# Loads moved between queues and a new order table in an eight-core graph-attention kernel

## What was changed

Four things are changed. The odd tiles of graph 0's x, and the constants `cols` and `beta`, are fetched on ScalarE's queue; before, x was on SyncE's queue and the constants on GpSimd's. The bias rows (1920 KB) are fetched after graph 0's spills and not before them. Every slot of the order table and the lags are new. The sets that share pieces between engines are new: GpSimd makes seven masks (before: one), multiplies ten diagonal blocks (before: eight, seven of them of graph 1), adds five of the final sums (before: three); VectorE makes the high part of five layer weights (before: two) and copies 18 units of probabilities (before: 15). The last slots of the table (`en`, `fo`) have large numbers, which set an order only.

```diff
-put("co", 0, -21.9)
-put("la", 0, -39.3, -34.7, -34.7, -28.6, 44.9, 47, 51.3, 54.9, 69, 71.6, 72.8, 74.3, 89.7, 91.2, 91.2, 95.1)
-put("lb", 0, -31.3, -30.9, -23.9, -23.9, 46.5, 49.5, 51.6, 56.3, 72, 72.8, 72.8, 77.2, 90.7, 91.7, 96.4, 98.2)
-put("h1", 0, -18.9, -18.9, -17.7, -16)
-put("wm", 0, -21.8, -19.7)
-put("wm", 0, 0.9, 9.7, 18.4, 21.8, 32.6, 32.8, first=3)
-put("wr", 0, -7.9, -4.3)
-put("qk", 0, -13.6, -13.6, -3.9, -0.5, 8.3, 10.6)
-put("wv", 0, -13.4)
-put("mk", 0, -9.7, -3.7, -1.6, 8.9)
-put("v", 0, -8.4, -7.3, -7.3, -7.3)
-put("wl", 0, -5.3, 3.2, 3.2, 11.2, 27.9, 30.7, first=3)
-put("la", 1, 1.8, 6.4, 10.1, 10.2, 90.6, 95.5, 100.6, 117.5, 138.3, 141.8, 145.7, 148.1, 176.3, 184, 188.5,
-    193.6)
-put("lb", 1, 5.5, 14, 14.8, 14.8, 91.9, 96.8, 112, 119.6, 141.3, 144.8, 148.6, 149.2, 177.4, 184.8, 194.4, 195.1)
-put("h1", 1, 13.1, 17.1, 17.1, 18)
-put("v", 1, 51.2, 51.2, 51.2, 53.2)
-put("mk", 1, 44.9, 47.4, 49.3, 52)
-put("qk", 1, 20, 24.3, 29.4, 33, 46.9, 48.8)
+put("co", 0, -78.4)
+put("la", 0, -146.4, -118.2, -118, -76.2, 44.8, 45, 51.7, 54.9, 69.2, 70.8, 72.3, 75.3, 90.2, 91.6, 94.9, 100.5)
+put("lb", 0, -67.2, -67.2, -54.5, -25.9, 45.2, 48.6, 52.6, 55.3, 69.5, 73.2, 74, 76.5, 91.6, 91.9, 96.7, 109.9)
+put("h1", 0, -53.1, -44.9, -23.4, -21.3)
+put("wm", 0, -61, -42.9)
+put("wm", 0, 3.1, 9.6, 16.3, 19.9, 29.1, 29.6, first=3)
+put("wr", 0, -17.3, -12.1)
+put("qk", 0, -21.1, -16.4, -3.6, 4.2, 8.4, 11.1)
+put("wv", 0, -58.6)
+put("mk", 0, -19.3, -18.9, -1.7, 2.6)
+put("v", 0, -11.1, -11.1, -1.7, 0.7)
+put("wl", 0, -68.2, -2.4, 5.2, 15.1, 21.1, 24.4, first=3)
+put("la", 1, -7.8, -7.3, -5.2, 5.6, 90.9, 95.7, 99.5, 117.5, 139.7, 144.2, 145.1, 157.6, 179.9, 183.3, 194.8,
+    215.8)
+put("lb", 1, 0, 0.1, 4.4, 8.7, 93.2, 97, 108.3, 118.9, 140.4, 146.3, 147.4, 157.8, 183.6, 186.5, 216.6, 222.2)
+put("h1", 1, 16.5, 17.2, 17.2, 19)
+put("v", 1, 49.3, 51.1, 52.4, 53.3)
+put("mk", 1, 45.9, 49.5, 49.5, 49.5)
+put("qk", 1, 20.5, 24.7, 29.1, 33.2, 44.1, 45.6)
...
 LAGS = {
-    "act": {"h1": 0.8, "qk": 1, "pv": 0.8, "xt": 0.6, "pr": 1.4, "wt": 0.6, "wm": 0.2, "ex": -0.7},
-    "dve": {"h1": 0.4, "qk": 0.9, "v": 0.4, "pv": 1.5, "ot": 0.6,
-            "xt": 0.1, "u": 0.6, "pr": 0.3, "wt": 0.6, "cx": 0.6, "ex": -0.3},
-    "pool": {"ot": 0.9, "pr": 1.8, "wt": 1.1, "wm": -1.1},
+    "act": {"h1": 0.5, "qk": 1.7, "pv": 1.1, "xt": 0.8, "pr": 1.8, "wt": 0.7, "wm": -0.2, "ex": -0},
+    "dve": {"h1": 0.7, "qk": 1.9, "v": 0.6, "pv": 8.2, "ot": 0.4,
+            "xt": 0.4, "u": -0, "pr": 0.3, "wt": 0.3, "cx": 0.7, "ex": 0.7},
+    "pool": {"ot": 0, "pr": -0.6, "wt": 0.7, "wm": 0.8},
 }
...
-VECTOR_TAKES = [{1, 9, 17, 20, 21, 29, 31, 33, 37, 40, 41}, {17, 28, 35, 47}]
-ACT_DIVIDES = {(1, 0), (1, 1), (1, 2), (1, 4), (1, 5), (1, 6), (1, 7)}
-POOL_BLOCKS = {(0, 7), (1, 1), (1, 2), (1, 3), (1, 4), (1, 5), (1, 6), (1, 7)}
-POOL_MASKS = {(1, 2)}
-POOL_SUMS = {(0, 1), (1, 0), (1, 1)}
-VECTOR_HIGH = {(0, 0), (0, 2)}
+VECTOR_TAKES = [{1, 9, 10, 17, 22, 27, 31, 32, 37, 40, 41}, {10, 12, 18, 19, 20, 26, 36}]
+ACT_DIVIDES = {(1, 0), (1, 1), (1, 2), (1, 3), (1, 4), (1, 5), (1, 6)}
+POOL_BLOCKS = {(0, 0), (0, 1), (0, 2), (0, 3), (0, 4), (0, 5), (0, 6), (1, 2), (1, 6), (1, 7)}
+POOL_MASKS = {(0, 0), (0, 1), (0, 2), (0, 3), (1, 1), (1, 2), (1, 3)}
+POOL_SUMS = {(0, 0), (0, 1), (0, 3), (1, 0), (1, 1)}
+VECTOR_HIGH = {(0, 1), (0, 2), (0, 3), (0, 4), (0, 5)}
...
@@ ScalarE, ahead of its slots
+            for t in range(1, T, 2):
+                nc.scalar.dma_start(x_res[:, 0, t, :], by_tile(x, 0)[:, t, :]).then_inc(x_loaded[t], 16)
+            nc.scalar.dma_start(col_t[:, :, :], cols).then_inc(const_dma, 16)
+            nc.scalar.dma_start(beta_t[:, 0:1], beta).then_inc(const_dma, 16)
@@ GpSimd, ahead of its slots
-            nc.gpsimd.dma_start(col_t[:, :, :], cols).then_inc(const_dma, 16)
-            nc.gpsimd.dma_start(beta_t[:, 0:1], beta).then_inc(const_dma, 16)
@@ SyncE
-            for t in range(T):
+            for t in range(0, T, 2):
                 sp_q.dma_start(x_res[:, 0, t, :], by_tile(x, 0)[:, t, :]).then_inc(x_loaded[t], 16)
...
             sp_q.dma_start(x_res[:, 1, :, :], by_tile(x, 1)).then_inc(x1_loaded, 16)
-            sp_q.dma_start(row_t[:, BV + 1:, :], rows[:, BV + 1:, :]).then_inc(rows_loaded, 16)
...
             pack(0, 5)
+            sp_q.dma_start(row_t[:, BV + 1:, :], rows[:, BV + 1:, :]).then_inc(rows_loaded, 16)
             pack(1, 0)
```

More of the change, by code:

```diff
@@ new lines @@
+put("h1", 1, 16.5, 17.2, 17.2, 19)
+put("v", 1, 49.3, 51.1, 52.4, 53.3)
+put("mk", 1, 45.9, 49.5, 49.5, 49.5)
+put("qk", 1, 20.5, 24.7, 29.1, 33.2, 44.1, 45.6)
+put("pv", 0, 5.5, 12.1, 14.8, 18.1, 23.6, 26.4, 31.3, 35.1, 39.4, 42.4, 47.9, 50.5)
+put("ot", 0, 9.1, 14.6, 20.4, 24.5, 31.5, 31.9, 37.9, 38, 42.1, 43.9, 50.1, 51.9)
+put("xt", 0, 52.6, 54, 56.5, 57.4, 72.6, 74.2, 77.3, 78.4)
+put("pv", 1, 56, 60.8, 63.8, 65.5, 72.9, 74, 78.2, 83.1, 86.8, 92.2, 95.2, 99)
+put("ot", 1, 58.4, 64.3, 67.2, 68.7, 76.1, 83.4, 84.5, 85.5, 88.1, 94.2, 96.5, 109.4)
@@ new lines @@
+put("xt", 1, 94.8, 101, 115.5, 121.7, 145, 152.4, 153.9, 159.2)
+put("pr", 0, 56.3, 57.6, 57.8, 61.2, 61.7, 62.1, 63, 63.9, 65.5, 65.5, 65.5, 67.7, 74.5, 76.6, 76.6, 79, 82.2,
+    82.6, 83.9, 83.9, 84.4, 85.1, 85.8, 87.3)
+put("u", 0, 58.2, 58.4, 60, 61.1, 79.3, 79.3, 80.6, 82.1)
+put("ex", 0, 60.8, 61, 62.3, 64.4, 81.5, 82.8, 84.2, 86.6)
+put("wt", 0, 62.3, 62.3, 65.1, 67, 82.7, 86.2, 87, 89.4)
+put("cx", 0, 68.1, 69.8, 71.2, 73.4, 88.2, 90.3, 92.7, 93.8)
+put("fo", 0, 93.9, 94.5, 102.5, 107)
@@ new lines @@
+put("pr", 1, 97.7, 97.7, 105.9, 115.4, 118.2, 119.6, 120.8, 121.2, 122.8, 127, 128.6, 131.3, 151.8, 153.6, 154.2,
+    158.4, 158.4, 158.4, 159.8, 163.8, 167.8, 167.8, 168, 175.8)
+put("u", 1, 123.9, 123.9, 123.9, 123.9, 160.4, 160.6, 161.5, 161.9)
+put("ex", 1, 124.6, 125.1, 128.6, 135.8, 161.7, 162.1, 162.1, 171.1)
+put("wt", 1, 129.2, 137.7, 138.1, 139.8, 167.9, 168.2, 175.6, 178.3)
+put("cx", 1, 138.8, 140.1, 140.3, 148.2, 176.4, 179.5, 188.2, 204)
+put("fo", 1, 191.5, 191.5, 232.7, 268.4)
@@ L143 @@
+put("en", 1, 128.6, 130.3, 130.7, 139.3, 162.5, 164.3, 164.3, 220.4)
 LAGS = {
[4 rows of a table removed]
[4 rows of a table added]
 }
```

## The program it belongs to

```python
h = relu(layernorm(x))                                   # x: (16, 512, 384)
# first part: attention with 12 heads of 32, masked by adj
q, k, v = split_heads(h @ Wq + bq), split_heads(h @ Wk + bk), split_heads(h @ Wv + bv)
scores = q @ k.T / sqrt(32) + beta * adj
scores = where(adj > 0, scores, -9e15)
x = x + softmax(scores) @ v
h = relu(layernorm(x))
# second part: two layers over the same graph
for layer in range(2):
    a = softmax(h @ h.T / sqrt(384)) * adj
    attn = a / (a.sum(-1) + 1e-10)
    ctx = (attn * upper) @ (h @ wl.T + bl) + diag(attn) * (h @ ws.T + bs) + (attn * lower) @ (h @ wr.T + br)
    h = relu(layernorm(ctx) * g + beta_ln)
x = x + h
```

## The kernel as it stood

| | before |
|---|---|
| median of 3 runs | 330.21 us (329.55 to 331.49) |
| the profiled execution | 329.92 us, span 327.7 us |
| spans of the 8 cores | 322.2 to 327.7 us |
| granted TensorE clock, mean of each core | 0.969 to 0.979 |
| TensorE busy | 299.7 us (91%) |
| VectorE busy | 255.9 us (78%) |
| ScalarE busy | 182.6 us (56%) |
| GpSimd busy | 121.3 us (37%) |

### One profiled run, no edit

The page is one execution under the profiler, slowest core; times in us unless marked ns, Lnnn a source line. Parts: engine busy times, 40 slices in busy tenths (PEclk is TensorE's granted clock), DMA queues, the critical chain, the costliest instruction groups (busy, mean ns, idle before and its releaser), DMA issues.

```text
span 327.7 us, 7083 instructions; the slowest of 8 cores (322.2 to 327.7 us)
## 1 busy us (share of the span) xinstructions
PE 299.7 (91%) x2486; PEld 193.6 (59%) x2486; DVE 255.9 (78%) x701; ACT 182.6 (56%) x434; POOL 121.3 (37%) x175
## 2 busy tenths in 40 slices
PE   5799999999787999999999999999999979999790
PEld 2553476566454676676666767666765646666450
DVE  3559669977496987479988876999997699858686
ACT  1335579999795958265855744774823261215510
POOL 6520707183631712031412041134465045431643
PEclk9899579999999999999999999999999999999797
DMA  7995565437655230000000000031110000000001
GB/s 152 293 323 198 142 187 162 120 81 151 153 123 189 79 118 4 0 3 0 3 0 2 2 0 3 1 74 56 51 50 0 2 0 0 3 0 2 1 24 72
DMA packets 14626, 23.13 MB, mean 71 GB/s; under 512 B 1408, under 2 KB 10112, under 8 KB 14464
## 3 DMA queue, kind: packets, MB, share of 16 engines
q1 hardware_dynamic: 13664, 19.14, 20.4%
q0 software_dynamic: 928, 3.54, 4.3%
HBM read 17.96 MB, written 4.72 MB: 69 GB/s over the span
## 4 chain that ended last, share of the span: by engine, by line
PE 59%; DVE 21%; DMA 7%; issue 5%; POOL 3%; ACT 3%; DVEq 0%; ACTq 0%; POOLq 0%
PE ps L429 23%; PE ps L435 13%; PE ps L512 7%; PE ps L485 6%; PE ps L472 5%; PE ps L537 4%; DVE sp L683 4%; DMA maskb<-in_adj 3%; DMA u_sb<-in_weights 2%; DMA beta_t<-in_beta 2%; DVE u_sb L819 2%; DVE xn L741 2%; DVE wt L850 2%; DVE xn L745 2%; PE ps L532 1%
## 5 line engine op out<-in xcount | busy, mean ns | idle before, releaser
L683 DVE CUSTOM_DVE_ANT_0 sp<-ps,maskb 128x512 f32<-128x512 f32 x96 | 64.9, 685 | 16.1 <-PE ps L537 12.5
L429 PE MATMUL ps<-w,ht 128*128 128x384 f16 x432 | 75.8, 326 | 0.5 <-DVE u_sb L808 0.3
L576 ACT ACTIVATE sp<-sp,neg_max 128x512 f32<-128x512 f32 x96 | 69.3, 723 | 8.3 <-DVE neg_max L683 8.1
L586 ACT ACTIVATE pt<-ps 128x512 f32<-128x512 f32 x81 | 48.4, 598 | 28.4 <-PE ps L435 25.4
L435 PE MATMUL ps<-ident,sp 128*128 128x128 f32 x384 | 60.8, 282 | 2.0 <-ACT pt L586 0.9
L429 PEld LDWEIGHTS ps<-w,ht 128*128 128x128 f16 x432 | 41.6, 98 | 27.0 <-issue 0.6
L435 PEld LDWEIGHTS ps<-ident,sp 128*128 128x128 f32 x384 | 46.1, 144 | 16.8 <-issue 9.0
L951 POOL TENSOR_TENSOR h<-hf,h 128x384 f16<-128x384 f32 x32 | 30.1, 949 | 47.4 <-ACT h L645 47.4
L537 PE MATMUL ps<-k_pack,q_pack 96*128 96x512 f16 x88 | 34.2, 388 | 2.6 <-DVE neg_max L683 2.6
L964 POOL TENSOR_TENSOR x_res<-x_res,o_n 128x128 f32<-128x128 f32 x24 | 11.6, 488 | 59.1 <-DVE o_n L801 59.1
L645 ACT ACTIVATE h<-hf 128x384 f16<-128x384 f32 x32 | 16.2, 520 | 23.1 <-DVE hf L844 23.1
(11 more groups left out here) (95 smaller groups left out, 473.5 us busy)
## 6 DMA issues: line engine op xcount, KB each, us to landing
q_pack<-heads SPq DMA_DIRECT2D x18, 128.0 KB, 2.9
k_pack<-heads SPq DMA_DIRECT2D x18, 128.0 KB, 2.8
maskb<-in_adj SPq DMA_DIRECT2D x8, 256.0 KB, 9.1
heads<-qk_split SPq DMA_DIRECT2D x8, 256.0 KB, 2.8
adj_mix<-in_adj SPq DMA_DIRECT2D x2, 1024.0 KB, 7.3
row_t<-in_rows SPq DMA_DIRECT2D x1, 1920.0 KB, 17.7
adj_mix<-in_weights POOLq DMA_DIRECT2D x3, 576.0 KB, 10.0
u_sb<-in_weights POOLq DMA_DIRECT2D x3, 576.0 KB, 7.1
```

The lines of the kernel that those rows point to most:

```text
L429: last = nc.tensor.matmul(dst, left(c, a), right(c, b), start=(n == 0), stop=(n == len(terms) - 1))
L576: nc.scalar.activation(sp[:, r, :], sp[:, r, :], ACT.Exp, bias=neg_max[:, n:n + 1], scale=-1.0, accum_out=z_att[:, n:n + 1]).then_inc(expe ...
L586: nc.scalar.activation(pt[:, n % PT_RING, :], ps[:, TURN_BANKS[n % 2], :], ACT.Copy).then_inc(pt_ready[0], 1)
L683: nc.vector.tensor_tensor_reduce(sp[:, r, :], ps[:, SCORE_BANKS[n % len(SCORE_BANKS)], :], maskb[:, t, :], -SCORE_SCALE, BIG, ALU.add, ALU ...
```

## Measured

Change in run time: +0.6%.

| | before | after |
|---|---|---|
| median | 329.39 us (326.9 to 331.49, 20 runs) | 331.24 us (328.84 to 333.28, 20 runs) |
| ratio | | 1.006, 95% interval 1.0034 to 1.0087 |
| the profiled execution | 329.92 us, span 327.7 us | 331.5 us, span 329.7 us |
| TensorE busy | 299.7 us | 295.3 us |
| GpSimd busy | 121.3 us | 148.5 us |

A forecast was written before the change was run, and what follows sets the result against it. TensorE, busy 299.7 of 327.7 us, was taken to bound the kernel, so only idle or slowed time could be recovered. The sum was 330.2 - 2.5 (start) - 2 (clock) + 0.5 (VectorE) = 326.2 us, range 320.5 to 332.

The forecast's parts named there:

- VectorE as the loser: Across the kernel, more copies and weight conversions fall to VectorE; 0.5 us given back.
- strongest way to a slower time: Clock falls later and longer while VectorE's five weight conversions, not two, delay the scores: 333 us; chance of slower 0.19.
- The start, forecast to gain 2.5 us: At the first projections: constants land by about 6 us, projections start near 10.5 instead of 12.99 us, gaining 2.5 us.
- The clock, forecast to give back 2 of 4.7 us: After 30 to 35 us: denser TensorE work may keep the clock up, recovering 2 us of 4.7 lost.
- The wait between 80 and 110 us, forecast to stay: TensorE's 5.25 us idle there, partly from the mask load behind graph 1's projection spills, was expected to stay.

## Review

### Why the prediction was wrong

It said that the kernel would become 1.2% faster (326.2 us), and it became 0.6% slower. The step that failed is one that its sum left out: the bias rows were to be loaded later, and the prediction put that move at nothing, without asking what else is loaded at their new place. It cost about 6 us (1.9%), more than all the gains together.

**The main cause.** The bias rows (1920 KB, on SyncE's queue) were moved behind graph 0's spills. There, near 56 us, they meet the load of layer weight 6 (576 KB, on GpSimd's queue). In the profiled execution the rows were issued 0.28 to 0.48 us behind that load on six of eight cores, the weight took 12.6 to 14.06 us to land, and VectorE waited 7.0 to 8.4 us for it at an in-order conversion, with scores, exponentials and TensorE stopped behind it. After that idle stretch TensorE's granted clock was 0.50 for several microseconds (70 to 76.8 us on the slowest core, about 2.1 us more). Those cores spanned 327.3 to 329.7 us. On the two others the rows came 1.6 and 1.8 us behind, the wait was 0.4 and 0.2 us, the clock stayed at 1.00, and they spanned 319.2 and 319.5 us. The metric takes the slowest core, so one unlucky core is enough; in the 20 executions one to six needed 327 us or more. With one wait added, so that the rows are issued only after that weight has landed, the changed kernel took 325.7 us, 0.988 of the kernel before (0.981 to 0.995); with the rows put back ahead of the spills it took 325.4 us, 0.987 of before (0.981 to 0.993). The change as it stands is at 1.006 (1.003 to 1.009). The cause of the outcome is thus shown: the place of one load.

**It takes the new order table as well.** The late rows alone, under the old table, made no difference: 328.7 us, ratio 0.999 (0.995 to 1.002). The old table issued weight 6 at 55.3 us, and ScalarE converted it at 67.5 us; the new one gives the conversion to VectorE and lets it arrive about 5.7 us after the issue (56.5 to 62.2 us). With this one conversion moved 3.5 slots later in the changed kernel, the loads still met on three cores (up to 14.5 us to land) but VectorE waited at most 3.6 us, and the time was 326.6 us, ratio 0.994 (0.990 to 0.998).

**VectorE as the loser.** The prediction set 0.5 us for the work that VectorE took over, and its strongest way to a slower time was five weight conversions on VectorE that delay the scores, with a clock that falls later. It had the right engine and the right instruction, but as work: the conversion costs 1.35 us, and what hurt was the transfer it waited for. The clock did fall later, at 70 us, but behind that wait. The diff has the warning: weight 6 is loaded at slot 11.2 and converted at 21.8 in the old table, and at 15.1 and 19.9 in the new one, so 10.6 slots between load and use became 4.8. The work moved from VectorE to GpSimd is not the cause either. With graph 0's masks on VectorE again and the rows still late, the kernel took 328.1 us, ratio 0.991 (0.988 to 0.995), and the core with the longest span was the single one on which rows and weight met closely (0.31 us apart, VectorE waiting 6.4 us). The two kernels that part the loads keep the masks on GpSimd and are the fastest of all.

**The start, forecast to gain 2.5 us: mis-sized.** The step was that beta, issued on ScalarE's queue, lands by about 6 us and the projections start near 10.5 us. Beta was issued 1.3 us sooner (2.19 and not 3.50 us) but took as long: 7.10 us on the slowest core, 5.6 to 7.4 us over the cores, against 7.08 us and 6.0 to 7.1 us on GpSimd's queue. So it landed at 9.3 us. The Trainium skill, in "DMA: Bandwidth & Descriptors", section "Issuing engines are not separate DMA queues", says that transfers of all issuing engines run on the same 16 DMA engines and that issuing from several saves only sequencer time; the trace agrees in that the other queue made beta's way no shorter. Then the new order of VectorE put the fourth tile's normalisation at 12.3 us, and TensorE, idle for 1.9 us before it, began the projections at 14.08 us on that core, later than the 12.99 us of before (medians over the cores 13.9 and 12.5). The queue moves alone, under the old table, gave 328.6 us, ratio 0.998 (0.994 to 1.001): a gain of up to 0.6% fits, the forecast 0.8% does not. What did come earlier are the first scores, at 22.99 us instead of 26.47 us on the slowest cores (medians over the cores 24.4 and 26.2; 25.3 with the queue moves alone). Most of that is the table's doing, which puts two V pieces behind them.

**The clock, forecast to give back 2 of 4.7 us: right there, and more.** From 32 to 50 us the mean granted clock of the eight cores was 0.77 before and 0.97 after, so the loss of 18 x 0.23 = 4.2 us fell to 18 x 0.03 = 0.6 us. In the slowest core's trace the clock from 35 to 45 us was 0.53 before and 1.00 after, and TensorE was busy for all 5 us from 30 to 35 us where it had been for 4.08. Which part of the change did this was not tried.

**The wait between 80 and 110 us, forecast to stay: wrong.** TensorE idled 5.25 us there before (3.5 us as a mean of the cores) and 0.63 us after (mean 0.6). Before, VectorE waited 2.6 us there for the mask load; after, no engine waited for a load in that stretch. Which of the moved pieces did it stays open. So without the collision the change is worth 1.2 to 1.3%, about the 1.2% forecast, but by another split, and that agreement is luck: the clock (3.6 us) and this wait (2.9 us as a mean) give more than the 4 us measured, and part is lost again elsewhere. With the rows held back until the weight has landed, for one, TensorE still idled 3.4 us from 60 to 80 us on the slowest core, where it had been 0.4 us before.

**What stays open.** What decides whose packets go first when the two issues lie close. The packets show what a lead of 1.6 us changed. On the two cores without the stall, the weight's last packets were moving (they ended at 60.2 and 60.7 us) when the first row packet moved (59.7 and 60.0 us). On the slowest core the weight's first packet moved 6.0 us after its issue, and on one core without the stall 1.6 us after; from first to last it then took 7.6 us, shared with the rows, and 3.7 us. These two delays, 4.4 and 3.9 us, are the 8 us between the landings (14.06 and 6.06 us). Who goes first went with whose issue ended first. GpSimd's issue lasts 0.85 us and SyncE's 0.43 us, so with a gap under about 0.4 us the rows' issue ends first. On all nine cores of three kernels where it did, 16 to 61 of the 128 row packets moved before the weight's first; on every other core with late rows the weight's packets began first. No run changed the length of an issue, so the cause of the order stays argued. It is also not the whole: on one stalled core the weight's packets began 0.2 us ahead of the rows' (gap 0.48 us), and VectorE still waited 8.1 us. With gaps of 0.55 and 1.0 us in the kernel with graph 0's masks on VectorE, the wait was 2.8 and 1.7 to 2.3 us. The Trainium skill, in "DMA: Bandwidth & Descriptors", section "Queues, rings and completion order", says that a DMA engine takes its queues in turn, one whole packet at a time. By that rule the rows, whose packets here are of 15,360 bytes, would get more of each turn than the weight with its packets of 4,608 bytes. The traces agree as far as that the small load, sharing with the large one, landed last on five of the six stalled cores (70.56 us, the rows at 70.20 us, on the slowest). The 6.0 us before the weight's first packet are far longer than one packet of the rows, which took about 0.8 us; what held it there was not found, and no run changed the sizes of the packets.

### What to carry to other kernels

When a large load is moved off a busy start, look for what else is in flight at its new place, and at how long the first in-order consumer of each of those loads has between issue and use; price the move as if the two loads shared the engines, and add the clock that an idle TensorE may lose (0.50 for 6.8 us here). When the metric is the slowest of several cores, read all cores of a trace before believing a mechanism: cores that escape the stall by a microsecond of luck show both the cause and what the change would be worth without it. Where such a collision is found, one wait on a landed load gave the gain back here, and a few slots more between load and use about two thirds of it.

### What the runs showed of the hardware that was not expected

- The same 576 KB load took 5.0 to 6.6 us with the 1920 KB held back until it had landed, 5.5 to 8.4 us with the 1920 KB issued 1.6 to 1.9 us behind it, and 12.6 to 14.5 us with the 1920 KB issued 0.2 to 0.5 us behind it on another queue (12.1 us on one core).
- The first packet of the late 576 KB load moved 1.6 us after its issue on a core where no packet of the large load was ahead, and 6.0 us after it on one where 47 of them were.
- TensorE stood idle from 65.1 us, its granted clock fell from 1.00 to 0.50 at 70 us, and it stayed there until 76.8 us although work came back at 72.6 us.
- A 0.5 KB load in the crowded start took 6.0 to 7.1 us on GpSimd's queue and 5.6 to 7.4 us on ScalarE's.
- The mask's two steps on a 128x512 fp32 tile took GpSimd three instructions of 1.93, 0.70 and 1.27 us, and VectorE two of 0.42 and 0.75 us. The Trainium skill, in "GPSIMD Engine Reference", section "4.1 Engine selection", puts GpSimd at about half VectorE's speed for two inputs and roughly at line rate for one; the comparison with a multiplication behind it, which has one input, took 1.93 us here against 0.42 us, so for this instruction the measurement decides against the page. Two multiplications on one input took GpSimd 0.70 us.
